# Expert routing weights applied after the down projections by VectorE instead of before them through TensorE

**Profiler page.** One profiled execution on the slowest core, in us unless ns is written; L12 is line 12 of the kernel. 1 busy time (PEld: TensorE's weight loads), 2 busy tenths in 40 slices (PEclk: granted clock), 3 DMA queues, 4 the chain that ended last, 5 costly groups with the idle time before them and its releaser, 6 DMA issues.

```text
span 76.5 us, 2554 instructions; the slowest of 8 cores (75.8 to 76.5 us)
## 1 busy us (share of the span) xinstructions
PE 67.7 (89%) x964; PEld 55.0 (72%) x964; DVE 60.2 (79%) x191; ACT 51.6 (67%) x138; POOL 43.5 (57%) x96
## 2 busy tenths in 40 slices
PE   3999999999596997899789797998999999999960
PEld 3889585658095871574674456978999999999950
DVE  3835999999998679987967899589797888098940
ACT  3302029999999978895592757999999588736200
POOL 7530039998914455999408995406588898341300
DMA  0979549810000000063000000000000000000011
GB/s 10 270 92 306 169 49 251 258 24 0 4 9 0 4 9 4 2 150 126 9 0 9 0 0 0 0 9 0 0 0 13 0 0 0 0 0 0 9 69 69
DMA packets 2204, 3.67 MB, mean 48 GB/s; under 512 B 512, under 2 KB 1680, under 8 KB 2064
## 3 DMA queue, kind: packets, MB, share of 16 engines
q1 hardware_dynamic: 2048, 3.31, 17.2%
q10 hardware_dynamic: 144, 0.20, 0.7%
HBM read 3.25 MB, written 0.26 MB: 46 GB/s over the span
## 4 chain that ended last, share of the span: by engine, by line
PE 56%; ACT 19%; POOL 10%; issue 6%; DVE 5%; ACTq 0%
ACT k_second L375 6%; PE score_bank L478 5%; PE o_bank L898 5%; PE d_bank L898 5%; PE score_bank L535 4%; POOL gu_lo L314 4%; ACT v_bd L399 4%; ACT probs_t L543 3%; PE score_bank L501 3%; PE score_bank L801 3%; PE o_bank L561 3%; PE score_bank L482 3%; PE c_bank L837 3%; PE score_bank L837 3%; POOL attend_rstd L200 2%
## 5 line engine op out<-in xcount | busy, mean ns | idle before, releaser
L871 POOL TENSOR_SCALAR up_one<-up_one 128x256 f32<-128x256 f32 x16 | 6.8, 426 | 8.3 <-ACT up_one L851 4.4
L509 DVE TENSOR_REDUCE neg_max<-score_bank 128x8 f32<-128x512 f32 x16 | 10.2, 678 | 0.9 <-PE score_bank L501 0.9
L543 ACT ACTIVATE probs_t<-score_bank 128x512 f32<-128x512 f32 x16 | 8.9, 601 | 0.9 <-PE score_bank L535 0.8
L535 PEld LDWEIGHTS score_bank<-near_sb,shifted 128*128 128x128 f32 x64 | 7.1, 141 | 2.5 <-DVE shifted L526 0.8
L535 PE MATMUL score_bank<-near_sb,shifted 128*128 128x128 f32 x64 | 8.7, 276 | 0.0
L878 DVE SCALAR_TENSOR_TENSOR silu<-silu,score_bank 128x256 f32<-128x256 f32 x16 | 6.1, 416 | 2.2 <-PE score_bank L801 1.7
L888 DVE TENSOR_TENSOR act_e<-silu,up_one 128x256 f32<-128x256 f32 x16 | 7.0, 475 | 0.0
L561 PEld LDWEIGHTS o_bank<-v_bd,probs_t 128*32 128x32 f32 x512 | 5.1, 110 | 2.6 <-ACT probs_t L543 2.2
L364 POOL TENSOR_TENSOR k_first<-keys,keys_sb 128x512 f32<-128x512 f32 x4 | 4.1, 1042 | 4.9 <-ACT keys L358 4.9
L561 PE MATMUL o_bank<-v_bd,probs_t 128*32 128x18 f32 x512 | 5.9, 187 | 1.0 <-ACT probs_t L543 1.0
L526 DVE SCALAR_TENSOR_TENSOR shifted<-score_bank,first_rstd,neg_scaled 128x512 f32<-128x512 f32 x8 | 5.8, 746 | 0.3
(11 more groups left out here) (217 smaller groups left out, 204.8 us busy)
## 6 DMA issues: line engine op xcount, KB each, us to landing
w_gate_up<-in_gate_up SPq DMA_DIRECT2D x1, 1024.0 KB, 11.6
w_down<-in_down SPq DMA_DIRECT2D x1, 512.0 KB, 4.0
w_sq<-in_squares SPq DMA_DIRECT2D x1, 448.0 KB, 5.8
far_sb<-in_far SPq DMA_DIRECT2D x1, 256.0 KB, 5.5
out<-x_sb SPq DMA_DIRECT2D x2, 128.0 KB, 1.8
early_sb<-in_early ACTq DMA_DIRECT2D x1, 192.0 KB, 3.2
near_sb<-in_near SPq DMA_DIRECT2D x1, 192.0 KB, 5.3
x_sb<-in_x_in SPq DMA_DIRECT2D x1, 192.0 KB, 5.2
```

Source lines behind the costliest of these rows:

```text
L509: dve.tensor_reduce(neg_max[:, i, s * HALF:(s + 1) * HALF], by_score(score_banks[i % 2][s][:]), AX.X, ALU.max, negate=True).then_inc(max_d ...
L535: mm = pe.transpose(score_banks[i % 2][s][:, n * P:(n + 1) * P], shifted[i % 2][:, s, n * P:(n + 1) * P], ident[:])
L543: act.activation(probs_t[i % 2][:, s * PAIRS:(s + 1) * PAIRS, :], score_banks[i % 2][s][:].rearrange("p (n t) -> p n t", t=P), ACT.Exp, sc ...
L871: pool.tensor_scalar(up_one[k][:], up_one[k][:], LIMIT + 1.0, 1.0 - LIMIT, ALU.min, ALU.max).then_inc(clipped, 1)
```

**Starting point.**

- time, median of 3 runs: 78.64 us (78.51 to 78.69)
- the profiled execution's own time: 78.33 us
- its span on the slowest core: 76.5 us (75.8 to 76.5 over the cores)
- granted TensorE clock: 0.998 to 1.000 on every core
- busy share of the span: TensorE 89%, VectorE 79%, ScalarE 67%, GpSimd 57%

**Computes.**

```python
logits = flat @ router_weight.T + router_bias
scores = softmax(logits)
topk_vals, topk_idx = top_k(scores, 2)
w = zeros((T, E)).at[arange(T)[:, None], topk_idx].set(topk_vals)
gu = einsum('th,ehf->tef', flat, gate_up_proj) + gate_up_bias
gate = minimum(gu[..., :I], 7.0)
up = clip(gu[..., I:], -7.0, 7.0)
glu = gate * sigmoid(gate * 1.702)
act = (up + 1.0) * glu
down = einsum('tei,eih->teh', act, down_proj) + down_bias
out = einsum('teh,te->th', down, w)
x = x + out
```

**Change tried.**

- The select matrix, the products that spread the weights, and the high and low split of the weights and of the down bias are gone. The operation that clamped and weighed the gate is gone too; the clamp moves into the product with the up part.
- Each unit's down projection now goes to a place of its own in PSUM. VectorE multiplies it by the routing weight, which is one number for each partition there, and adds it to x: two operations of 128x128 for each unit, 32 in all.
- The weighted biases are a separate float32 product for each half, added to x by VectorE after expert 3.
- The second half's powers e^z were GpSimd's pow. Now z is lowered by 1, ScalarE computes s = Silu(z), and VectorE forms s / (z - s), which equals e^z.
- The order of steps is new on all four engines, in the attention and mixing blocks as well.

The core of the diff:

```diff
@@ -159,13 +155,13 @@
         logits = [sb(f"logits{g}", [P, HALF_TILES, EXPERTS]) for g in range(HALVES)]
         row_stat = [sb(f"row_stat{g}", [P, 3, HALF_TILES]) for g in range(HALVES)]
         ranked = [sb(f"ranked{g}", [P, HALF_TILES, 2 * EXPERTS]) for g in range(HALVES)]
+        power_rest = sb("power_rest", [P, HALF_TILES, EXPERTS])
         powers = [sb(f"powers{g}", [P, HALF_TILES, EXPERTS]) for g in range(HALVES)]
         top = [sb(f"top{g}", [P, HALF_TILES, EXPERTS]) for g in range(HALVES)]
         marked = [sb(f"marked{g}", [P, HALF_TILES, 2 * EXPERTS]) for g in range(HALVES)]
         chosen = [sb(f"chosen{g}", [P, HALF_TILES, EXPERTS]) for g in range(HALVES)]
         w_tok = [sb(f"w_tok{g}", [P, HALF_TILES, EXPERTS]) for g in range(HALVES)]
-        w_split = [sb(f"w_split{g}", [P, HALF_TILES, 2, EXPERTS]) for g in range(HALVES)]
-        w_tok_t = [sb(f"w_tok_t{g}", [P, HT], F32R) for g in range(HALVES)]
+        w_rows = [sb(f"w_rows{g}", [EXPERTS, HT]) for g in range(HALVES)]
         silu = sb("silu", [P, SLOTS, HT])
         up_one = [sb(f"up_one{k}", [P, HT]) for k in range(SLOTS)]
         act_e = [sb(f"act_e{k}", [P, HT]) for k in range(SLOTS)]
...
@@ -240,14 +235,8 @@
         def set_more_constants(dve):
             for t in range(TILES):
                 dve.memset(here_before[t][:, 1, :, 0:1], 0.0).then_inc(shift_zeroed, 1)
-            dve.memset(e_base[:], E_BASE).then_inc(ranked_set, 1)
             for g in range(HALVES):
                 dve.memset(ranked[g][:], 1.0).then_inc(ranked_set, 1)
-
...
@@ -284,17 +273,8 @@
             dve.tensor_tensor(up_bias[:], gu[:, :, 1], ones[:], ALU.add).then_inc(biases_ready, 1)
 
         def set_down_bias(dve):
-            dve.wait_ge(route_loaded, 64)
-            dve.scalar_tensor_tensor(bias_alpha[:], w_down_bias[:], ALPHA, zeros[:, 0:D], ALU.mult, ALU.add).then_inc(down_bias_ready, 1)
-            dve.wait_ge(down_bias_ready, 1)
-            dve.tensor_tensor(bias_hi[:], bias_alpha[:], zeros[:, 0:D], ALU.add).then_inc(down_bias_ready, 1)
-            dve.wait_ge(down_bias_ready, 2)
-            dve.tensor_tensor(bias_lo[:], bias_alpha[:], bias_hi[:], ALU.subtract).then_inc(down_bias_ready, 1)
-
-        def set_select(dve):
-            dve.wait_ge(keys_loaded, 16)
-            dve.wait_ge(zeros_set, 1)
-            dve.tensor_tensor(select[:], keys_sb[:, COL_SELECT:COL_SELECT + EXPERTS], zeros[:, 0:EXPERTS], ALU.add).then_inc(select_ready, 1)
+            dve.wait_ge(route_loaded, 48)
+            dve.tensor_scalar(bias_alpha[:], w_down_bias[:], ALPHA, None, ALU.mult).then_inc(down_bias_ready, 1)
 
         def load_exp(act):
 
...
@@ -668,16 +648,21 @@
 
         mt_ready, mt_copied, lo_ready, logits_ready = (sem(n) for n in ("mt_ready", "mt_copied", "lo_ready", "logits_ready"))
         chain = [sem(f"chain{g}") for g in range(HALVES)]
-        powered, w_turned, w_copied, w_spread, w_biased = (sem(n) for n in ("powered", "w_turned", "w_copied", "w_spread", "w_biased"))
+        formed = sem("formed")
+        powered, w_turned, w_copied, biases_summed = (sem(n) for n in ("powered", "w_turned", "w_copied", "biases_summed"))
         gu_ready, gate_copied, silu_done, up_copied = (sem(n) for n in ("gu_ready", "gate_copied", "silu_done", "up_copied"))
-        clipped, weighed, act_ready = sem("clipped"), sem("weighed"), sem("act_ready")
-        down_done, summed, finished = sem("down_done"), sem("summed"), sem("finished")
+        clipped, act_ready = sem("clipped"), sem("act_ready")
+        down_done = sem("down_done")
+        summed = [sem(f"summed{g}") for g in range(HALVES)]
         MOE_BANKS = [e_bank, score_banks[0][1]]
         GU_BANKS = [c_bank, score_banks[0][0]]
-        SPREAD_BANKS = score_banks[1]
-        SUM_BANKS = [o_bank, d_bank]
+        OUT_BANKS = [score_banks[1][0], score_banks[1][1], o_bank, d_bank]
+        out_of = lambda u: (GU_BANKS[u % 2], 0) if u == UNITS - 2 else (OUT_BANKS[u // 2 % 4], u % 2)
         COL_LOGITS = HT
-        LINKS = 11
+        LINKS = 10
+        BIAS_AT = EXPERTS // 2
+        SUM_STEPS = HALF_TILES * EXPERTS + 1
+        sum_step = lambda e, j: HALF_TILES * e + j + (e >= BIAS_AT)
 
         def measure_moe(dve, t):
...
@@ -728,24 +713,34 @@
             lg_ps = MOE_BANKS[g][:, COL_LOGITS:COL_LOGITS + HALF_TILES * EXPERTS].rearrange("p (j e) -> p j e", e=EXPERTS)
             dve.wait_ge(logits_ready, g + 1)
             if g == 0:
-                dve.wait_ge(route_loaded, 64)
+                dve.wait_ge(route_loaded, 48)
             dve.tensor_tensor(logits[g][:], lg_ps, router_rows[:].unsqueeze(1).to_broadcast([P, HALF_TILES, EXPERTS]), ALU.add).then_inc(chain[g], 1)
             dve.wait_ge(chain[g], 1)
             dve.tensor_reduce(row_stat[g][:, 0, :], logits[g][:], AX.X, ALU.max, negate=True).then_inc(chain[g], 1)
             dve.wait_ge(chain[g], 2)
             if g == 0:
-                dve.wait_ge(ranked_set, 1 + HALVES)
-            dve.tensor_tensor(ranked[g][:, :, 0:EXPERTS], logits[g][:], by_expert(row_stat[g][:, 0, :]), ALU.add).then_inc(chain[g], 1)
+                dve.wait_ge(ranked_set, HALVES)
+            below = 0.0 if g == 0 else -1.0
+            dve.scalar_tensor_tensor(ranked[g][:, :, 0:EXPERTS], logits[g][:], below, by_expert(row_stat[g][:, 0, :]), ALU.add, ALU.add).then_inc(chain[g], 1)
 
         def raise_first(act):
 
             act.wait_ge(chain[0], 3)
             act.activation(powers[0][:], ranked[0][:, :, 0:EXPERTS], ACT.Exp).then_inc(powered, 1)
 
-        def raise_logits(pool, g):
-            pool.wait_ge(ranked_set, 1)
-            pool.wait_ge(chain[g], 3)
-            pool.tensor_tensor(powers[g][:], e_base[:], ranked[g][:, :, 0:EXPERTS], ALU.pow).then_inc(powered, 1)
+        def raise_second(act):
+
+            act.wait_ge(chain[1], 3)
+            act.activation(powers[1][:], ranked[1][:, :, 0:EXPERTS], ACT.Silu).then_inc(powered, 1)
+
+        def form_powers(dve):
+
+            dve.wait_ge(powered, HALVES)
+            dve.tensor_tensor(power_rest[:], ranked[1][:, :, 0:EXPERTS], powers[1][:], ALU.subtract).then_inc(formed, 1)
+            dve.wait_ge(formed, 1)
+            dve.reciprocal(power_rest[:], power_rest[:]).then_inc(formed, 1)
+            dve.wait_ge(formed, 2)
+            dve.tensor_tensor(powers[1][:], powers[1][:], power_rest[:], ALU.mult).then_inc(formed, 1)
 
         def rank_experts(dve, g):
 
@@ -762,7 +757,10 @@
 
         def weigh_experts(dve, g):
 
-            dve.wait_ge(powered, g + 1)
+            if g == 0:
+                dve.wait_ge(powered, 1)
+            else:
+                dve.wait_ge(formed, 3)
             dve.tensor_reduce(row_stat[g][:, 1, :], powers[g][:], AX.X, ALU.add).then_inc(chain[g], 1)
             dve.wait_ge(chain[g], 7)
             dve.reciprocal(row_stat[g][:, 2, :], row_stat[g][:, 1, :]).then_inc(chain[g], 1)
@@ -770,50 +768,26 @@
             dve.wait_ge(chain[g], 9)
 
             dve.scalar_tensor_tensor(w_tok[g][:], chosen[g][:], 1.0 / ALPHA, by_expert(row_stat[g][:, 2, :]), ALU.mult, ALU.mult).then_inc(chain[g], 1)
-            dve.wait_ge(chain[g], 10)
-            dve.tensor_tensor(w_split[g][:, :, 0, :].bitcast(F32R), w_tok[g][:], zeros[:, 0:HALF_TILES * EXPERTS].rearrange("p (j e) -> p j e", e=EXPERTS), ALU.add).then_inc(chain[g], 1)
-            dve.wait_ge(chain[g], 11)
-            dve.tensor_tensor(w_split[g][:, :, 1, :], w_tok[g][:], w_split[g][:, :, 0, :], ALU.subtract).then_inc(chain[g], 1)
 
         def turn_weights(pe, g):
 
-            pe.wait_ge(chain[g], LINKS + 1)
+            pe.wait_ge(chain[g], LINKS)
             for j in range(HALF_TILES):
-                mm = pe.transpose(MOE_BANKS[g][0:2 * EXPERTS, j * P:(j + 1) * P], w_split[g][:, j].rearrange("p s e -> p (s e)"), ident[:])
+                mm = pe.transpose(MOE_BANKS[g][0:EXPERTS, j * P:(j + 1) * P], w_tok[g][:, j, :], ident[:])
             mm.then_inc(w_turned, 1)
 
         def copy_weights(act, g):
             act.wait_ge(w_turned, g + 1)
-            if g == 0:
-                act.wait_ge(rows_zeroed, 1 + HALVES)
-            act.copy(w_tok_t[g][0:2 * EXPERTS, :], MOE_BANKS[g][0:2 * EXPERTS, 0:HT]).then_inc(w_copied, 1)
-
-        def spread_weights(pe, n):
-
-            g, first = divmod(2 * n, EXPERTS)
-            pe.wait_ge(w_copied, g + 1)
-            if n == 0:
-                pe.wait_ge(select_ready, 1)
-                pe.wait_ge(probs_ready, 2 * RUNS)
-            if n >= 2:
-                pe.wait_ge(weighed, 2 * (n - 1))
-            for k in (0, 1):
-                mm = pe.matmul(SPREAD_BANKS[n % 2][:, k * HT:(k + 1) * HT],
-                               select[:, first + k:first + k + 1].to_broadcast([P, P]), w_tok_t[g][:], start=True, stop=True)
-            mm.then_inc(w_spread, 1)
-
-        def start_sums(pe, g):
-
+            act.copy(w_rows[g][:], MOE_BANKS[g][0:EXPERTS, 0:HT]).then_inc(w_copied, 1)
+
+        def sum_biases(pe, g):
```

(256 more changed lines are left out.)

53 lines of the change are left out of this document (19 added, 34 removed).

**After the run.** Change in run time: -1.0%.

The changed kernel takes 77.79 us against 78.58 us in the same comparison, a ratio of 0.9898 with a 95% interval of 0.9869 to 0.9927. That is 0.8 us less.

A forecast was written before the change was run, and what follows sets the result against it. TensorE was taken to bound the kernel where the change acts. Of 2.1 us less TensorE work some 0.9 us would be left, the moved attention order adding nothing: 78.64 - 0.9 = 77.7 us, range 76.7 to 78.9 us.

The forecast's parts named there:

- the two terms for the expert block: Expert block: the last gate-up product ends 0.7 us earlier, and the end behind it takes 4.0 us, not 4.2.
- TensorE bounds the expert block: From 52.0 to 70.2 us TensorE is busy for all of 18.20 us, VectorE for 14.21.
- TensorE loses 2.1 us: Expert block: TensorE sheds spreading (2.1 us) and old bias products (0.9), gains float32 bias products (0.9): 2.1 us less.
- the price of a down unit: TensorE, expert block: two of the four new float32 bias products cost what one down unit costs, 0.45 us.
- 4.0 us from the last gate-up product to VectorE's end, against 4.2: End of the expert block: about 16 operations behind the last gate-up product take 4.0 us, against 4.2 before.
- the 1 us allowed for: VectorE, expert block: with 32 overlapping additions at about 0.22 us each, its total stays within 1 us of the old.
- The moved order of the attention stages at nothing: Attention stages, ahead of the expert block: their moved order was put at no change in time.
- The powers are off the path: Second half's weights: exp by Silu and the missing pow only affect when these are ready, off the path; no size given.
- the rival: Expert block: 32 additions without overlap, 9.2 us against 6.7 of weighings, make TensorE wait; about 79.6 us; slower 0.20.

**Why the prediction was right, and where its sum was not.**

The prediction was 77.7 us and the time is 77.79. The direction and the mechanism, TensorE relieved of work while it bounds the expert block, were right. That the size fits is luck: the two terms for the expert block promised 0.9 us and brought 0.26 us in the trace, and changes ahead of the block, put at nothing, brought the rest.

**Main cause.** The kernel is faster for two reasons of similar weight. With the new expert block alone it took 77.93 us against 78.46 (ratio 0.9935), and with only the new order of the attention and mixing stages it took 78.18 us (ratio 0.9958); 0.51 and 0.33 us add up to the measured 0.79 within the intervals. In the expert block the saving is TensorE's: when 16 products of the removed ones' size, 1.9 us, were put back without use, the kernel took 79.91 us, 2.2 us more. Core by core, the traces put 0.26 us between the last exp of the attention and the end, 0.16 us of the new expert block's gain between the first exp and the last, and 0.40 us of the new order's ahead of the first exp.

**TensorE bounds the expert block: right.** Before, it was busy for 18.20 of 18.20 us from 52.0 us on. After, it is still full from 60 to 69 us, and the run with the products put back shows that work added to it counts in full. Behind the last gate-up product this ends: TensorE's chain stops at 70.9 us, and VectorE adds until 73.43 us.

**TensorE loses 2.1 us: too large.** The spreading is indeed 2.1 us in the chain of waits before (0.52 + 0.47 + 0.47 + 0.62 on core 7). But the old bias products were 0.8 us, not 0.9, and a new float32 bias product of a half takes 0.64 us, where the price of a down unit, 0.45 us, had been put in for it. Net it is 2.1 + 0.8 - 1.3 = 1.6 us. Since four more down units and one of the two bias products now stand ahead of the last gate-up product, the saving up to there was forecast at 0.7 us; it measured 0.49 (22.27 to 21.78 us from the last exp of the attention), and the bias product's 0.19 us more explain most of the gap.

**4.0 us from the last gate-up product to VectorE's end, against 4.2: the step that failed in sign.** It measured 4.25 us, against 4.02 before. The old figure was too large: the prediction's own rows, 3.58 us of down projections from 70.22 us and an addition that ends at 74.25, give 4.03 us. The new one was too small. Additions were priced at 0.22 us each and take 339 ns, about 0.28 us with their overlap, which for the last eight makes 0.5 us; the bias product ahead of them takes 0.64 us, not 0.45. Against that, the additions of units 10 and 11, counted behind the last gate-up product, were done at 68.91 us on core 7, ahead of its end at 69.17. No run splits the miss between these. So the end gives back 0.23 us where 0.2 us had been expected as a gain, and VectorE's work from 52 us to its end grew from 17.28 to 18.94 us, more than the 1 us allowed for. Together the expert block brings 0.26 us in the trace and not 0.9: most of what TensorE sheds, VectorE's longer end takes back.

**The moved order of the attention stages at nothing: wrong, and it covered the other misses.** With that order alone the kernel was 0.33 us faster (0.20 to 0.46), with an unchanged expert block behind it. Six idle products that keep TensorE busy no longer stand ahead of the first query projections, and the first exp comes 5.48 us after the first scores, not 5.88. GpSimd's three memsets, which the rewrite drops, were not in the sum either: with them moved to GpSimd's idle start the way from the first exp to the last was 0.13 us shorter on every core. No row of that part had been priced.

**The powers are off the path: wrong for the new order.** With GpSimd's pow back between the clips of units 6 and 7 the changed kernel took 81.31 us. The pow takes 2.96 us, the clips stand behind it, and VectorE now asks for unit 7's clip ahead of the routing weights, so it waits for 3.37 us. In the kernel before, that unit's product came after the weights, and VectorE waited only 0.5 us for the same pow (2.91 us there). The powers from Silu cost ScalarE 0.22 us and VectorE three operations of 0.17 to 0.25 us, and are what allows this order.

**VectorE as the next limit: the rival had half of it.** It said that 32 additions of 286 ns without overlap, 9.2 us, would make TensorE wait, for 79.6 us. The additions do overlap, but each takes longer, and at 0.28 us they come to 9.0 us, nearly the rival's price. Its consequence did not follow: in the changed kernel TensorE waits only once from 60 us on, for 0.3 us behind the last gate-up product. But when 1.9 us of gate-up products were left out of the second half, the kernel took 76.94 us, only 0.6 us less, with VectorE busy for 4.00 of 4.00 us. The change moved the block close to a balance of the two engines.

The Trainium skill, page "VectorE: DVE Perf Modes", section "The TRN2 errata — SBUF-src ops pay a fixed extra latency per instruction", says that VectorE's operations with a source in SBUF pay a fixed cost per instruction, and gives (N + 151)/0.96 ns for a float32 tensor_tensor addition. For 128 columns that makes an estimate of 291 ns. This trace agrees for that operation, here with one input in PSUM (292 ns for 128x128, 425 ns for 128x256). The weighted addition is another operation and took 339 ns; for it the measured row decides.

**What stays open.** The new expert block alone gains 0.51 us (0.35 to 0.67), of which the traces place 0.26 us in the block and 0.16 us between the first exp and the last. With the memsets alone moved to GpSimd's idle start the kernel before took 78.41 us against 78.46 (ratio 0.9997, 0.9979 to 1.0014): the time can't tell their 0.13 us from nothing. The remaining 0.1 us lies within the interval and within the scatter of the first score products' start. The other small steps that the rewrite drops, one VectorE copy and the select columns of a load, and the idle products of the new order were not tried one by one.

**What to carry to other kernels.**

When work moves off the engine that bounds a stage, price three things apart: what leaves that engine net of what replaces it, what the receiving engine needs behind the last product, and what stands in its queue when it needs something from a slow engine. One long instruction on an otherwise idle engine is free only while nothing behind it is wanted early; a new order can make it the bound. And a sum that comes out right is no proof of its terms: here an unpriced new order brought 0.33 us and helped to hide that the block itself brought, in the trace, under a third of what was forecast.

**What the runs showed of the hardware.**

- With GpSimd's pow put back, TensorE waited for 0.9 and 0.7 us within some 2 us, and behind these waits the granted clock of four cores fell to 0.50 (1.2 GHz) for about 3 us (0.70, 0.50 and 0.95 in three stretches of 2 us on core 3), in the same execution in which the four others with the same waits kept 1.00. The cores at full clock spanned 77.5 to 78.2 us, the others 78.9 to 79.8 us. The Trainium skill, page "TensorE: Matmul & The Clock Gate", section "Part 1: The HAM clock gate", says that the state takes only the two levels and that the moment of a change varies between runs since the gate's observation does not start with the kernel. The 0.50 beside the 1.00 agrees; the 0.70 and 0.95 are averages over stretches that hold a change.
- GpSimd's pow of 128x16 float32 numbers took 2.96 us, seven times a clip of 128x256 numbers (0.40 us).
- A VectorE scalar_tensor_tensor of 128x128 with a PSUM input and one number per partition takes 339 ns, where a tensor_tensor of the same shape with a PSUM input takes 292 ns.
- A float32 bias product of two 128x128 outputs from 8 partitions takes 0.64 us on the chain, more than the 0.45 us of two with 128 partitions.
